# Attention with two query halves gathered in one output bank, turned once per 16 slots

### What is the reference?

```python
xn = layernorm(x)                                  # x: 4 batches x 1024 rows x 128
q, k, v = split(xn @ Wqkv + bqkv)                  # 16 heads of 8 columns each
scores = q @ k.T / sqrt(8) - slope[h] * |i - j|
s = (softmax(scores) @ v) @ Wout + bout
g = silu(moe(xn))                                  # 8 experts, 2 chosen per row, hidden size 512
out = x + s * g
```

### What does the change do?

The values of a head now stand in 18 columns, 9 zeros and then 8 values and the ones. For the first query half the weights are taken from column 9 on, for the second from column 0 on, so that the results of the two halves land in rows 0 to 8 and 9 to 17 of a head's 32 rows, and the bank adds up over 16 slots. It is copied and turned once per group of heads; only the last group still has an output for each half, 17 outputs in all. A key tile's values take 96 columns and not 59, and there are two value buffers instead of three, the second in `xn2`.

```diff
 VW = HD + 1
-VG = GH * VW + (32 - VW)
+VH = 2 * VW
+VG = 96
 CH = H // P
...
 ALL_ROUNDS = B * HG * QH
+LAST_GROUP = B * HG - 1
+OUTPUTS = LAST_GROUP + QH
 MAXIMA = 3 * GH * QT
...
-        recip = sb("recip", [P, 2, QT, GH, 1])
+        recip = sb("recip", [P, 2, QT, GH, QH])
...
         V_COLS = HG * KT * VG
-        v_tiles = [work[:, L:L + V_COLS], work[:, L + V_COLS:L + 2 * V_COLS], attn_flat[:, 2 * L:2 * L + V_COLS]]
+        v_tiles = [work[:, L:L + V_COLS], xn2[:, 0:V_COLS]]
         v_sb = [tile.rearrange("p (g k c) -> p g k c", g=HG, k=KT) for tile in v_tiles]
...
-            return slot // KT - 1 if slot > 0 and slot % KT == 0 else None
+            if slot == ALL_SLOTS - KT:
+                return LAST_GROUP
+            return slot // SLOTS - 1 if slot > 0 and slot % SLOTS == 0 else None
+
+        def halves_of(n):
+
+            return (0, 1) if n < LAST_GROUP else (n - LAST_GROUP,)
...
                 u_fills.take(*piece)
-        u_fills.take("output", ALL_ROUNDS - 1)
+        u_fills.take("output", OUTPUTS - 1)
         u_fills.take("turn", B - 1, 1)
...
                 for h in range(GH):
-                    nc.gpsimd.memset(tile.rearrange("p (n c) -> p n c", c=VG)[:, :, h * VW + HD:(h + 1) * VW],
+                    nc.gpsimd.memset(tile.rearrange("p (n c) -> p n c", c=VG)[:, :, (h + 1) * VH - 1:(h + 1) * VH],
                                      1.0).then_inc(pool_set, 1)
...
             pool.wait_ge(rstd2_ready, 1)
+            pool.wait_ge(v_stored[1], 16 * (B // VT))
             for b in range(B):
...
-            nc.scalar.activation(recip[:, 0, 0, 0], ones_sb[:, 0:1], ACT.Identity)
+            nc.scalar.activation(recip[:, 0, 0, 0, 0:1], ones_sb[:, 0:1], ACT.Identity)
...
                     take_maxima(round_of(slot, 2))
-                if slot >= 0 and slot % KT == KT - 1:
-                    output_copy(slot // KT, slot)
+                if output_at(slot + 1) is not None or slot == ALL_SLOTS - 1:
+                    output_copy(OUTPUTS - 1 if slot == ALL_SLOTS - 1 else output_at(slot + 1), slot)
                 gate = gate_at(slot)
...
                 for n, k in enumerate(tiles):
-                    dst = v_sb[b % VT][:, :, k, 0:GH * VW].rearrange("p g (h c) -> p g h c", c=VW)[:, :, :, 0:HD]
+                    dst = v_sb[b % VT][:, :, k, 0:GH * VH].rearrange("p g (h c) -> p g h c", c=VH)[:, :, :, VW:VW + HD]
                     src = ps[:, V_BANK + c, n * VC:n * VC + D].rearrange("p (g h c) -> p g h c", g=HG, c=HD)
...
                 dve.wait_ge(rstd2_ready, 1)
-                dve.wait_ge(v_stored[2], 16)
                 rstd2 = rstd[:, B:].rearrange("p b t -> p (b t)")
...
                 u = u_at["output", n]
-                b, hg, qh, _ = at_slot(n * KT)
+                b, hg = divmod(min(n, LAST_GROUP), HG)
                 o = ps[:, pair(u), :].rearrange("p (t h c) -> p t h c", t=QT, h=GH)
+                halves = halves_of(n)
                 dve.wait_ge(s_ps, u + 1)
-                v.reciprocal(recip[:, n % 2], o[:, :, :, HD:VW]).then_inc(recip_ready, 1)
+                v.reciprocal(recip[:, n % 2, :, :, halves[0]:halves[-1] + 1],
+                             o[:, :, :, halves[0] * VW + HD:halves[-1] * VW + HD + 1:VW]).then_inc(recip_ready, 1)
                 dve.wait_ge(recip_ready, n + 1)
-                first = b * KT + qh * QT
-                dst = attn[:, first:first + QT, hg * GH * HD:(hg + 1) * GH * HD].rearrange("p t (h c) -> p t h c", c=HD)
-                tt(dst, o[:, :, :, 0:HD], recip[:, n % 2].broadcast_to([P, QT, GH, HD]), ALU.mult).then_inc(s_free, 1)
+                for qh in halves:
+                    first = b * KT + qh * QT
+                    dst = attn[:, first:first + QT, hg * GH * HD:(hg + 1) * GH * HD].rearrange("p t (h c) -> p t h c", c=HD)
+                    i = tt(dst, o[:, :, :, qh * VW:qh * VW + HD],
+                           recip[:, n % 2, :, :, qh:qh + 1].broadcast_to([P, QT, GH, HD]), ALU.mult)
+                i.then_inc(s_free, 1)
...
                 attention_slot(slot)
-            take_output(ALL_ROUNDS - 1)
+            take_output(OUTPUTS - 1)
             project("turn", B - 1, 1)
...
                         pe.wait_ge(values_in[hg], 16 * (b + 1))
-                    pe.wait_ge(o_free, slot // KT + 1)
+                    if qh == 0 or slot // SLOTS == LAST_GROUP:
+                        pe.wait_ge(o_free, 1 + slot // SLOTS + qh)
                 if part == 0:
                 for h in range(GH):
-                    at = key_tile(j, h) * VG + h * VW
+                    at = key_tile(j, h) * VG + h * VH + (1 - qh) * VW
                     i = mm(ps[32 * h:32 * h + 32, O_BANK, cols], vg[:, hg, at:at + 32], probs[:, slot % 2, h, cols],
-                           start=j == 0 and part == 0, stop=j == KT - 1 and part == 1, skip_group_check=True)
+                           start=qh == 0 and j == 0 and part == 0, stop=qh == 1 and j == KT - 1 and part == 1,
+                           skip_group_check=True)
                 if part == 1:
...
                 if what == "turn":
-                    pe.wait_ge(s_free, read_once(u_at["output", ((b + 1) * HG - 1) * QH + half]))
+                    n = (b + 1) * HG - 1
+                    pe.wait_ge(s_free, read_once(u_at["output", n + half if n == LAST_GROUP else n]))
                 else:
...
                 attention_slot(slot)
-            turn_output(ALL_ROUNDS - 1)
+            turn_output(OUTPUTS - 1)
             project("turn", B - 1, 1)
```

### Where does the old version spend its time?

One profiled execution on the slowest core, in us unless ns is written; L12 is line 12 of the kernel. 1 busy time (PEld: TensorE's weight loads), 2 busy tenths in 40 slices (PEclk: granted clock), 3 DMA queues, 4 the chain that ended last, 5 costly groups with the idle time before them and its releaser, 6 DMA issues.

```text
span 939.1 us, 28325 instructions
## 1 busy us (share of the span) xinstructions
PE 881.6 (94%) x11324; PEld 507.0 (54%) x11325; DVE 789.0 (84%) x1164; ACT 689.6 (73%) x1436; POOL 248.2 (26%) x261
## 2 busy tenths in 40 slices
PE   4778999998999999999999999999999999999996
PEld 3423444544444444445444444499999945444453
DVE  7998999997899999999999999944444489999773
ACT  4602888876788888888888888855555588888873
POOL 5780000003777000000000000022222267777300
PEclk9955999999999999999999999999999999999999
DMA  9997503039715032130303123022222142111051
GB/s 208 258 401 217 99 4 64 4 64 332 180 56 118 24 53 48 20 64 4 64 4 65 34 34 64 18 61 64 64 66 65 57 83 55 34 46 45 7 136 46
DMA packets 55153, 78.24 MB, mean 83 GB/s; under 512 B 9666, under 2 KB 34791, under 8 KB 54935
## 3 DMA queue, kind: packets, MB, share of 16 engines
q1 hardware_dynamic: 45192, 50.54, 23.3%
q0 software_dynamic: 9360, 25.83, 8.5%
q10 hardware_dynamic: 490, 0.29, 0.1%
HBM read 44.12 MB, written 32.51 MB: 82 GB/s over the span
## 4 chain that ended last, share of the span: by engine, by line
PE 74%; DVE 14%; DMA 4%; ACT 3%; SPq 2%; issue 2%; POOL 0%; DVEq 0%; ACTq 0%
PE ps L1184 26%; PE ps L1136 17%; PE ps L1114 9%; DVE row_max L917 8%; PE ps L1273 7%; PE ps L1282 7%; PE ps L1099 5%; ACT work L663 2%; SPq L457 2%; PE ps L1160 2%; DVE w_sb L784 1%; DMA k_dram<-attn 1%; DMA qf<-max_dram 1%; PE ps L1266 1%; DMA max_dram<-max_rows 1%
## 5 line engine op out<-in xcount | busy, mean ns | idle before, releaser
L663 ACT ACTIVATE work<-ps 128x512 f32<-128x512 f32 x1024 | 555.7, 596 | 126.3 <-PE ps L1099 75.7
L917 DVE TENSOR_REDUCE row_max<-ps 128x1 f32<-128x1024 f32 x512 | 614.1, 1222 | 38.6 <-PE ps L1099 23.0
L1114 PE MATMUL ps<-kf,qf 60*128 60x512 bf16 (+4 forms) x1536 | 343.9, 320 | 12.7 <-DVE attn L775 6.4
L1136 PE MATMUL ps<-qf,kf 63*128 63x512 bf16 (+4 forms) x1536 | 337.1, 310 | 7.1 <-DMA qf<-max_dram 6.6
L1184 PE MATMUL ps<-work,vg 128*32 128x256 f32 x4096 | 329.3, 393 | 5.5 <-issue 3.4
L1136 PEld LDWEIGHTS ps<-qf,kf 63*128 63x128 bf16 x1536 | 92.7, 94 | 211.3 <-ACT work L663 172.8
L1099 PE MATMUL ps<-ahead_sb,diag 64*128 64x64 f16 x2560 | 193.5, 191 | 0.0
L1099 PEld LDWEIGHTS ps<-ahead_sb,diag 64*128 64x128 f16 x2560 | 159.9, 96 | 47.1 <-issue 3.8
L591 POOL DMA_DIRECT2D slot_y<-slot_out x71 | 38.3, 540 | 409.1 <-DVE slot_out L1025 409.0
L1114 PEld LDWEIGHTS ps<-kf,qf 60*128 60x128 bf16 x1536 | 106.4, 95 | 48.5 <-DVE row_max L917 20.7
L708 ACT ACTIVATE work<-ps,bias_cols 128x128 f32<-128x128 f32 x284 | 81.2, 368 | 62.9 <-PE ps L1273 62.9
(11 more groups left out here) (155 smaller groups left out, 492.8 us busy)
## 6 DMA issues: line engine op xcount, KB each, us to landing
qf<-q_dram SPq DMA_DIRECT2D x64, 192.0 KB, 4.9
kf<-k_dram SPq DMA_DIRECT2D x32, 192.0 KB, 5.9
slot_x<-picked POOLq DMA_DIRECT2D x1, 4608.0 KB, 15.7
slot_in<-slot_x SPq DMA_DIRECT2D x71, 64.0 KB, 1.8
slot_y<-slot_out POOLq DMA_DIRECT2D x71, 64.0 KB, 1.8
xn<-in_L_attn_x SPq DMA_DIRECT2D x8, 512.0 KB, 6.2
w_sb<-in_L_ffn_w POOLq DMA_DIRECT2D x2, 2048.0 KB
vg<-v_dram SPq DMA_DIRECT2D x16, 236.0 KB, 6.7
```

The source lines that it names most:

```text
L663: nc.scalar.activation(probs[:, slot % 2, h], ps[:, t % T_BANKS, :], ACT.Exp).then_inc(exp_done, 1)
L917: reduce(row_max[:, r % 2, h, qt % QT:qt % QT + 1], ps[:, pair(u):pair(u) + 2, :].rearrange("p b q -> p (b q)"), AX.X, ALU.max).then_inc(s ...
L1114: i = mm(bank[:, a - first:z - first], q[:, BEFORE if past else AFTER, :], kf[rows, hg, h // 2, a:z], start=n == 0, stop=n == len(parts_of ...
L1136: i = mm(bank[:, a - first:z - first], keys, qf[rows, hg, h // 2, AFTER if past else BEFORE, a:z], start=n == 0, stop=n == len(parts_of) - ...
```

### How long did it take before?

| | |
|---|---|
| median of 3 runs | 946.51 us (942.66 to 947.46) |
| the profiled execution | 940.8 us, its span 939.1 us |
| PE busy | 881.6 us (94%) |
| DVE busy | 789.0 us (84%) |
| ACT busy | 689.6 us (73%) |
| POOL busy | 248.2 us (26%) |

### What was predicted before the run?

The prediction took DVE to set the pace in attention, PE close behind, and saturated DMA engines to bound the prologue. It summed 946.5 - 13.5 + 6.5 = 939.5 us, between 932 and 946.

### Did it help?

Change in run time: -1.1%.

| | before | after |
|---|---|---|
| median | 946.99 us (942.66 to 948.08, 4 runs) | 934.74 us (932.76 to 936.81, 4 runs) |
| the profiled execution | 940.8 us | 934.83 us |
| its span | 939.1 us | 933.1 us |
| PE busy | 881.6 us | 871.8 us |
| DVE busy | 789.0 us | 787.8 us |

The ratio is 0.989, 95% interval 0.9863 to 0.9917: 10.4 us off 946.99 (7.9 to 13.0). The profiled execution of the kernel before was a quick one, so the two spans differ by only 6.0 us.

A forecast was written before the change was run, and what follows sets the result against it.

The forecast's parts named there:

- the two opposing terms: Fewer outputs in attention, 13.5 us off; wider value stores in the prologue, 6.5 us added.
- The price of one output: End of each attention round: three half-slots around an output take 1.31 us more; 15 breaks removed give 19.7 us.
- The second multiplication: At the 15 outputs serving two halves: one more multiplication of 0.29 us each, 4.4 us back.
- the engine that sets the pace: Attention stages: DVE, with two score maxima of 1.22 us each per slot of about 2.4 us, PE close behind.
- a guess: Attention outputs: some breaks will be cheaper than the one read, so 13.5 us off, not 15.3.
- The prologue: Before the first slot's maxima: wider value stores on saturated DMA engines delay the start by 6.5 us, nearly all exposed.
- The bytes: Prologue value stores grow from 944 to 1,536 KB each; with two groups loaded before the first slot, about 2.7 MB more.

### Why was the prediction right, and where its terms were off?

The forecast was 939.5 us between 932 and 946, faster; the kernel before had 946.99 us and the change took 934.74, ratio 0.989. The direction and the two opposing terms were right: fewer outputs save time, and wider value stores delay the start. Both terms were too large, so their errors partly cancelled: 13.5 us of gain against 12.5 in the traces, and 6.5 us of delay against 4.5. The net forecast was 7.0 us off; the timed ratio gives 10.4 (7.9 to 13.0), so the change did better than the forecast.

**Main cause.** The kernel is faster because 15 of 32 outputs (copy on ACT, four turns on PE, reciprocal and multiplication on DVE) are gone from a loop in which PE and DVE have hardly any slack: in a round of 19.91 us without an output PE was busy for 19.91 and DVE for 19.63. With 17 outputs and the values laid out as before (the two halves then add up in the same rows, so that the values are mixed, but the instructions of the outputs are those of the change) the kernel took 931.20 us with three value buffers and 928.41 with two, against 944.39. These are ratios of 0.987 and 0.984, against 0.989 for the change. With the wide value layout alone and 32 outputs it took 944.94 us, ratio 1.0015.

**The price of one output: forecast 1.31 us, measured 1.00.** The prediction took the length of the three half-slots around an output less three without one (a half-slot is one pass of weighing the values; 4.88 - 3.57 us). Locally that is still so after the change. But over a whole round (eight slots, from one copy of the maxima to the next) part of it is made up: a round with an output takes 20.90 us and one without 19.91. The step that failed is reading a break from its own window and not from the period of the whole round.

**The second multiplication: forecast 15 x 0.29 = 4.4 us, measured nothing.** Rounds with an output take 20.90 us with one multiplication or two, and also with a third one added, in a kernel that had the same span as the second trace of the change, 932.2 us. The prediction took DVE as the engine that sets the pace and went on to charge it at the outputs. Between outputs DVE is nearly full (19.63 of 19.91 us), but in a round with one it is busy for 19.95 of 20.90 us, and the added work fits into what is left. With both errors the sum was 15.3 us, by luck close to 15 x 1.00 = 15.0, and was cut to 13.5 on a guess. From the second round on, the traces of the change (two) and of the kernels with 17 outputs and narrow values (two) are 12.5 us shorter in the mean than the three with 32 outputs. That the guess came near this was luck too: 2.6 us of what was missing lie in the last stretch, where a collision stands that the prediction didn't name.

**The prologue: forecast +6.5 us, measured +4.5 at the first send.** The value tiles grew from 944 to 1,536 KB, the first maxima go out behind the last key store, and that send moved from 82.0 us (mean of four traces with narrow values: 81.29, 82.71, 82.18, 81.77) to 86.5 (mean of three with wide ones: 85.85, 86.98, 86.63). That it is the width and not the two buffers is shown by the kernel with narrow values and two buffers, which sends at 81.77. The bytes were forecast rightly: up to this send the four narrow traces moved 24.1 to 24.2 MB and the three wide ones 26.9, which is 2.7 MB more. The step that was mis-sized is their price, all of them at 409 GB/s. In the windows of the kernel before and of the change, with the granted clock, the DMA share and GB/s at the end of the rows:

```profile
0.00:81.29 81.29, 53.91 (x250) 29.14 (x252) 73.63 (x193) 28.14 (x52) 50.36 (x43) 0.79 0.96 297
30.00:50.00 20.00, 11.57 (x56) 7.15 (x54) 19.97 (x41) 10.56 (x18) 15.61 (x9) 0.94 0.97 255
50.00:60.00 10.00, 7.18 (x37) 2.96 (x38) 8.45 (x14) 0.00 (x0) 9.90 (x5) 0.50 1.04 395
```

```profile
0.00:86.98 86.98, 57.24 (x260) 30.57 (x262) 77.28 (x195) 28.26 (x52) 50.01 (x38) 0.79 0.97 309
30.00:50.00 20.00, 12.36 (x58) 7.58 (x56) 19.20 (x36) 11.14 (x20) 15.62 (x9) 1.00 0.97 297
50.00:60.00 10.00, 5.61 (x30) 2.21 (x30) 7.63 (x16) 0.00 (x0) 9.47 (x4) 0.50 1.04 350
```

At 60 to 70 us (the rows of that window stand with the two profiles) both are near their most, at 409 and 415 GB/s. From 30 to 60 us the wide kernels moved more in the same time, 9.6 MB in the mean of their three traces against 8.7 in the four narrow ones. (2.7 - 0.9) MB at 409 GB/s is 4.4 us, close to the 4.5 seen in the means. In this one pair the gain up to 60 us is smaller (297 against 255 GB/s, then 350 against 395) and the delay larger, 86.98 - 81.29 = 5.7 us. The engines were not idle before 60 us, as their share was 0.97 in both kernels; why the same share moved more bytes stays open. The Trainium skill, page "DMA: Bandwidth & Descriptors", section "Where 436 GB/s comes from", puts the ceiling of the SBUF side at 435 GB/s; the 409 to 415 GB/s here lie below it. The same section says that for transfers between HBM and SBUF the HBM side, about 358 GB/s, binds; with one core at work this trace shows 409 to 415, and the measurement decides.

**The last stretch gave little back.** Between the experts and the last round three outputs went, but only 0.4 us of 3.0 arrived in the mean of four traces; in a fifth, that of the change with a third multiplication, 2.5 us did. In round 29 small operations of DVE collide with wide ones of GpSimd, and in four of the five traces the granted clock fell right after (last section). The prediction had no such term.

**What stays open.** The wide layout alone delays the start by 4.1 us in the traces, while timing puts its cost at 1.4 us (-0.5 to 3.4), and at 3.3 us beside the 17 outputs (0.9892 against a mean of 0.9857). How much of the delay attention makes up isn't settled, nor is what wide values in three buffers would do. The mean spans of the two traces of each kernel differ by 8.3 us (940.95 against 932.65), and the timed ratio says 10.4 (7.9 to 13.0); these agree within the interval. Which part of an output costs its 1.00 us, the copy on ACT or the turns on PE, wasn't taken apart.

### What carries over to other kernels?

Price a periodic interruption by the period of the loop with it and without it, not by the gap around it, and charge an engine for work added in the gap only as far as it has no idle time there. Removing interruptions paid in full where the loop was steady (6.9 us for 7 outputs); check the stretches where another engine's work falls, since a loop that has shifted in phase meets it elsewhere. Pricing all the added bytes of a wider layout at the full rate gave too much here: 6.5 us against 4.5 seen.

### What did the runs show of the hardware?

**A small DVE operation lasts until GpSimd's wide operation ends.** The split of the maxima on DVE, 128x16 elements, takes 0.17 us as a rule. In the change, the timeline of DVE in round 29 to 30 shows (start, duration):

```profile
832.75 1.79 DVE L935 CAST max_cols<-row_max 128x16 bf16<-128x16 f32 x1
834.45 1.21 DVE L926 TENSOR_REDUCE row_max<-ps 128x1 f32<-128x1024 f32 x1
835.59 0.81 DVE L939 TENSOR_TENSOR max_cols<-row_max,max_cols 128x16 bf16<-128x16 f32 x1
...
837.54 1.28 DVE L942 TENSOR_TENSOR max_cols<-max_rest,max_cols 128x16 bf16<-128x16 f32 x1
```

And that of GpSimd:

```profile
832.61 1.90 POOL L624 TENSOR_TENSOR xn<-xn,choice_w 128x1024 f32<-128x1024 f32 x1 [1.63 <-DMA picked<-slot_y,slot_ids]
834.47 1.90 POOL L624 TENSOR_TENSOR picked<-picked,choice_w 128x1024 f32<-128x1024 f32 x1
836.44 2.35 POOL L626 TENSOR_TENSOR xn<-xn,picked 128x1024 f32<-128x1024 f32 x1
```

Each small operation begins while a wide one runs and ends within 0.04 us of it: 834.54 and 834.51, 836.40 and 836.37, 838.82 and 838.79. The reductions, which read PSUM, keep their 1.21 us. The Trainium skill, page "SBUF — State Buffer", section "Who interferes with whom", says that casts can take, and tensor_tensor with two SBUF inputs uses part of, a port pair shared with GpSimd that is an exclusive lock, while tensor_reduce on trn2 never contends. The trace agrees. In the kernel before the cast began later within the GpSimd operation and took 0.60 us:

```profile
841.71 0.60 DVE L926 CAST max_cols<-row_max 128x16 bf16<-128x16 f32 x1
```

**The hold came out one for one, and in some traces clock was lost too.** The cast and the two tensor_tensor that read two SBUF tiles took 1.9 to 3.9 us together in round 29, where they take 0.5 us as a rule. The table has all eight traces; the stretch at half clock is read from the granted clock of the windows, times are in us:

| | the three operations | round 29 | then at clock 0.50 | round 30 |
|---|---|---|---|---|
| wide layout alone | 1.94 | 21.08 | none | 21.75 |
| before | 2.69 | 21.83 | none | 21.75 |
| before, again | 3.51 | 22.65 | none | 21.75 |
| third multiplication | 3.64 | 22.90 | none | 20.76 |
| the change, again | 3.80 | 23.01 | 3.4 | 21.68 |
| 17 outputs, 2 buffers | 3.80 | 23.06 | 3.4 | 21.64 |
| the change | 3.88 | 23.10 | 6.8 | 23.12 |
| 17 outputs, 3 buffers | 3.92 | 23.15 | 6.8 | 23.13 |

Round 29 has an output in all of them, and its length less the three operations is 19.14 us in the first three rows and 19.21 to 19.26 in the others: within these traces every further microsecond of holding came out as one of the round. An undisturbed round with an output has 20.90 us, so by an estimate from these rows the first 1.2 us of holding were absorbed (20.90 - 19.14 - 0.5). Windows of the change; the third number from the right is the granted clock:

```profile
832.00:836.00 4.00, 3.14 (x54) 1.53 (x52) 3.96 (x4) 2.47 (x5) 3.39 (x2) 1.00 0.00 0
836.00:840.00 4.00, 3.07 (x32) 0.95 (x28) 4.00 (x6) 2.55 (x5) 3.84 (x3) 0.81 0.02 4
840.00:844.00 4.00, 4.00 (x40) 1.92 (x40) 2.81 (x3) 1.99 (x4) 3.24 (x4) 0.50 0.10 26
```

And of the change with the third multiplication:

```profile
836.00:840.00 4.00, 2.60 (x32) 0.96 (x28) 4.00 (x5) 2.42 (x5) 3.92 (x2) 1.00 0.00 0
840.00:844.00 4.00, 3.74 (x52) 1.74 (x54) 4.00 (x5) 2.39 (x6) 3.50 (x3) 1.00 0.04 10
```

In the change PE was busy for 3.14 and 3.07 of 4 us while DVE was held, and the clock then went from 1.00 (2.4 GHz) to 0.50 (1.2 GHz). Most of the stretch at half clock lies in round 30, which has no output in the kernels with 17. There it took 20.76 us at full clock, 0.9 us more with 3.4 us at half clock and 2.4 us more with 6.8. In the third-multiplication kernel the same holding left the clock at 1.00, so a hold of this size doesn't always cost clock. All this is read from the rows; no run moved GpSimd's work away to show it.
